# Last normalization of a graph network: one pass over all node tiles on VectorE, or five groups shared with ScalarE

### What is the reference?

```python
def _layernorm(x, axis=-1, eps=1e-05):
    m = jnp.mean(x, axis=axis, keepdims=True)
    v = jnp.var(x, axis=axis, keepdims=True)
    return (x - m) / jnp.sqrt(v + eps)

def _L3_gnn_ref(x, edge_index, W, b):
    n = x.shape[0]
    row = edge_index[0]
    col = edge_index[1]
    h = x @ W + b
    agg = jax.ops.segment_sum(h[col], row, num_segments=n)
    deg = jax.ops.segment_sum(jnp.ones((edge_index.shape[1],), dtype=h.dtype), row, num_segments=n)
    inv_deg = jnp.where(deg > 0, 1.0 / jnp.where(deg > 0, deg, 1.0), 0.0)
    return agg * inv_deg[:, None]
...
x = _layernorm(x + _L3_gnn_ref(x, edge_index, L3_gnn_W, L3_gnn_b), axis=-1)
```

### What was edited?

The 25 tiles are handled as five groups of five. VectorE adds the means and takes the statistics of one group, then does the same for the next group, and after that makes the reciprocal root and a `shift` (minus mean times reciprocal root) of the group before. ScalarE takes a square root for each group and computes `res = x3 * root + shift` for each tile by an activation with a scale column and a bias column. VectorE's last sweep is gone. SyncE's stores are unchanged, one for each group, and wait for ScalarE's count instead.

```diff
--- before.py
+++ after.py
@@ -2943,9 +2943,10 @@
     x3, res = mem.sb("x3", [P, NT, D]), mem.sb("res", [P, NT, D])
     inv, stats = mem.sb("inv", [P, NT]), mem.sb("stats", [P, NT, 6])
     mv, root = mem.sb("mv", [P, NT, 2]), mem.sb("root", [P, NT])
+    shift = mem.sb("shift", [P, NT])
     pss = [mem.ps(f"s{q}", [128, HF, 512]) for q in range(2)]
-    listed, landed, x3_in, sel_made, summed, added, var_made, root_made, made, done = (mem.sem(n) for n in (
-        "listed", "landed", "x3_in", "sel_made", "summed", "added", "var_made", "root_made", "made", "done"))
+    listed, landed, x3_in, sel_made, summed, added, var_made, root_made, made, done, shifted = (mem.sem(n) for n in (
+        "listed", "landed", "x3_in", "sel_made", "summed", "added", "var_made", "root_made", "made", "done", "shifted"))
     x_in = [mem.sem(f"x{q}") for q in range(RING)]
     vec = nc.vector
     GROUP = 5
@@ -2996,8 +2997,23 @@
 
         @block.scalar
         def _(act):
-            act.wait_ge(var_made, 1)
-            nc.scalar.activation(root[:], root[:], ACT.Sqrt).then_inc(root_made, 1)
+            def take_root(g):
+                act.wait_ge(var_made, g + 1)
+                here = root[:, g * GROUP:(g + 1) * GROUP]
+                nc.scalar.activation(here, here, ACT.Sqrt).then_inc(root_made, 1)
+
+            def norm(g):
+                act.wait_ge(shifted, g + 1)
+                for t in range(g * GROUP, (g + 1) * GROUP):
+                    last = nc.scalar.activation(res[:, t, :], x3[:, t, :], ACT.Identity, bias=shift[:, t:t + 1],
+                                                scale=root[:, t:t + 1])
+                last.then_inc(made, 1)
+
+            take_root(0)
+            for g in range(1, NT // GROUP):
+                take_root(g)
+                norm(g - 1)
+            norm(NT // GROUP - 1)
 
         @block.vector
         def _(dve):
@@ -3040,23 +3056,31 @@
             vec.reciprocal(inv[:], inv[:])
             dve.wait_ge(x3_in, 16)
             dve.drain()
-            for t in range(NT):
-                vec.scalar_tensor_tensor(x3[:, t, :], agg[:, t, 0:D], inv[:, t:t + 1], x3[:, t, :], ALU.mult, ALU.add)
-            dve.drain()
-            for t in range(NT):
-                vec.bn_stats(stats[:, t, :], x3[:, t, :])
-            dve.drain()
-            for t in range(NT):
-                vec.bn_aggr(mv[:, t, :], stats[:, t, :])
-            dve.drain()
-            vec.tensor_scalar(root[:], mv[:, :, 1], 1e-5, None, ALU.add).then_inc(var_made, 1)
-            dve.wait_ge(root_made, 1)
-            vec.reciprocal(root[:], root[:])
-            dve.drain()
-            for t in range(NT):
-                last = vec.tensor_scalar(res[:, t, :], x3[:, t, :], mv[:, t, 0:1], root[:, t:t + 1], ALU.subtract, ALU.mult)
-                if t % GROUP == GROUP - 1:
-                    last.then_inc(made, 1)
+            def add_means(g):
+                for t in range(g * GROUP, (g + 1) * GROUP):
+                    vec.scalar_tensor_tensor(x3[:, t, :], agg[:, t, 0:D], inv[:, t:t + 1], x3[:, t, :], ALU.mult, ALU.add)
+                dve.drain()
+                for t in range(g * GROUP, (g + 1) * GROUP):
+                    vec.bn_stats(stats[:, t, :], x3[:, t, :])
+                dve.drain()
+                for t in range(g * GROUP, (g + 1) * GROUP):
+                    vec.bn_aggr(mv[:, t, :], stats[:, t, :])
+                dve.drain()
+                at = slice(g * GROUP, (g + 1) * GROUP)
+                vec.tensor_scalar(root[:, at], mv[:, at, 1], 1e-5, None, ALU.add).then_inc(var_made, 1)
+
+            def make_shift(g):
+                at = slice(g * GROUP, (g + 1) * GROUP)
+                dve.wait_ge(root_made, g + 1)
+                vec.reciprocal(root[:, at], root[:, at])
+                dve.drain()
+                vec.scalar_tensor_tensor(shift[:, at], mv[:, at, 0], -1.0, root[:, at], ALU.mult, ALU.mult).then_inc(shifted, 1)
+
+            add_means(0)
+            for g in range(1, NT // GROUP):
+                add_means(g)
+                make_shift(g - 1)
+            make_shift(NT // GROUP - 1)
 
 
 def build(nc, dr):
```

### Where does the old version spend its time?

One profiled execution on the slowest core, in us unless ns is written; L12 is line 12 of the kernel. 1 busy time (PEld: TensorE's weight loads), 2 busy tenths in 40 slices (PEclk: granted clock), 3 DMA queues, 4 the chain that ended last, 5 costly groups with the idle time before them and its releaser, 6 DMA issues. The chain is left out here.

```text
span 5805.0 us, 71815 instructions
## 1 busy us (share of the span) xinstructions
PE 3909.2 (67%) x17120; PEld 2896.3 (50%) x17121; DVE 3008.5 (52%) x6900; ACT 1974.3 (34%) x4675; POOL 3564.8 (61%) x2851
## 2 busy tenths in 40 slices
PE   6699922398577778867777634444679999645553
PEld 6588821254455554445555523333357776433332
DVE  6566636621455552255555434444467888433334
ACT  0122200000466561156666212212079998200000
POOL 0244412067787763588775578885677776478884
PEclk6799965699788888978888855555789999865565
DMA  0000001333666653466664323333355555243332
GB/s 8 26 11 11 11 22 33 97 81 65 163 174 170 160 138 83 92 178 173 167 162 116 78 70 82 84 84 80 89 125 151 149 148 138 75 105 84 83 84 72
DMA packets 536310, 568.75 MB, mean 98 GB/s; under 512 B 327551, under 2 KB 419741, under 8 KB 535787
## 3 DMA queue, kind: packets, MB, share of 16 engines
q0 software_dynamic: 349600, 362.07, 25.9%
q1 hardware_dynamic: 183190, 197.61, 12.0%
q10 hardware_dynamic: 3250, 6.40, 0.4%
HBM read 470.75 MB, written 92.22 MB: 97 GB/s over the span
## 5 line engine op out<-in xcount | busy, mean ns | idle before, releaser
L1262 POOL DMA_INDIRECT sum_gx_sb<-scratch_xw,keep_k_row_step_sb x1272 | 1595.7, 1255 | 422.9 <-issue 360.7
L1375 PE MATMUL sum_a_ps<-sum_gx_sb,sum_sel_sb 125*125 125x258 f32 (+1 forms) x4320 | 1192.2, 438 | 439.6 <-ACT sum_gx_sb L1311 178.1
L1375 PEld LDWEIGHTS sum_a_ps<-sum_gx_sb,sum_sel_sb 125*125 125x125 f32 x4320 | 919.1, 238 | 627.9 <-issue 429.6
L1311 ACT ACTIVATE sum_gx_sb<-sum_gx_sb,sum_wt_sb 125x129 f32<-125x129 f32 x3312 | 981.8, 388 | 524.0 <-DVE sum_wt_sb L1504 510.2
L1169 POOL DMA_INDIRECT scratch_grouped<-keep_k_value_sb,keep_k_place_sb x400 | 481.8, 1205 | 249.7 <-issue 131.7
L2500 POOL DMA_INDIRECT filter_gx_sb<-scratch_h,keep_k_src_step_sb x424 | 529.4, 1249 | 168.9 <-issue 99.1
L2976 POOL DMA_INDIRECT source_gx_sb<-scratch_h,source_grouped_sb x424 | 528.2, 1246 | 140.4 <-issue 116.4
L2988 PE MATMUL source_s_ps<-source_gx_sb,source_sel_sb 125*125 125x257 f32 x848 | 368.8, 611 | 312.2 <-DMA source_gx_sb<-scratch_h,source_grouped_sb 311.5
L2988 PEld LDWEIGHTS source_s_ps<-source_gx_sb,source_sel_sb 125*125 125x125 f32 x848 | 245.2, 302 | 435.8 <-issue 196.5
L2562 PE MATMUL filter_ps<-filter_m_sb,filter_h_sb 128*125 128x256 f32 x1696 | 386.7, 381 | 7.2 <-DVE filter_h_sb L2632 3.7
L3016 DVE TENSOR_TENSOR keep_agg_sb<-source_s_ps,keep_agg_sb 125x257 f32 x424 | 181.0, 427 | 387.9 <-PE source_s_ps L2988 378.4
(11 more groups left out here) (515 smaller groups left out, 6758.8 us busy)
## 6 DMA issues: line engine op xcount, KB each, us to landing
scratch_hots<-sum_cuts_sb SPq DMA_DIRECT2D x108, 244.1 KB
filter_sel_sb<-scratch_hots SPq DMA_DIRECT2D x106, 244.1 KB
filter_ea_sb<-in_ea_t SPq DMA_DIRECT2D x848, 24.4 KB
sum_gx_sb<-scratch_xw,keep_k_row_step_sb POOLq DMA_INDIRECT x1272
scratch_xw<-gate_xsb_sb SPq DMA_DIRECT2D x50, 253.9 KB
scratch_xw<-attend_xsb_sb SPq DMA_DIRECT2D x25, 507.8 KB
filter_gx_sb<-scratch_h,keep_k_src_step_sb POOLq DMA_INDIRECT x424
source_gx_sb<-scratch_h,source_grouped_sb POOLq DMA_INDIRECT x424
```

Of the source, the lines that this page charges most:

```text
L1262: nc.gpsimd.indirect_dma_start(out=gx[:, q, j, :], out_offset=None, in_=table, in_offset=bass.IndirectOffsetOnAxis(ap=keep["row_step"][:, ...
L1311: last = nc.scalar.activation(here, here, ACT.Copy, scale=wt[q][:, h, j:j + 1])
L1375: last = mm(psa[b][0:P, half, 0:BF], sel[:, 0, p, j, :], gx[:, q, at, half * BF:(half + 1) * BF], **flags)
```

### How fast was the old version?

| what | value |
|---|---|
| median of three runs | 5801.5 us (5797.69 to 5801.84) |
| the profiled execution's own time | 5807.12 us |
| span of the profile | 5805.0 us |
| granted TensorE clock over the span | 0.778 |
| PE / DVE / ACT / POOL busy | 67% / 52% / 34% / 61% |
| chain that ended last, the largest line | POOL `source_gx` L2976, 7% of the span |

### What did the forecast say?

The prediction took five back-to-back stores at 121 GB/s to bound the end, set by the first store's issue. Issuing it 10.9 us earlier gave 5801.5 - 10.9 = 5790.6 us, range 5786.5 to 5796.

### What happened to the run time?

The kernel needs nearly the same time, 0.18% less.

| | before | after |
|---|---|---|
| median, 20 runs each | 5803.26 us | 5794.17 us |
| ratio (95% interval) | | 0.9982 (0.9975 to 0.9989) |
| the profiled execution's own time / span | 5807.12 / 5805.0 us | 5787.44 / 5785.3 us |
| tail: clamp of the counts to the end of the span | 52.6 us | 41.8 us |
| first store issued, us into the tail | 23.5 | 12.8 |

The account below looks back on a forecast made before the run.

Parts of the forecast that it names:

- The stores, back to back, set the end: Last stage: five stores of 3.2 MB run at a flat 121 GB/s, 26.7 us, so the first store's issue sets the end.
- The first store is issued 10.9 us earlier: First group of the last stage: its store is issued at about 5765.0 instead of 5775.84 us.
- Later groups keep up with the stores, so nothing is lost behind the first: Groups after the first: one every 5.05 us, just under the 5.3 us of a store, so stores stay back to back.
- The 8.2 us taken off VectorE give nothing more: VectorE's final arithmetic in the last stage: the 8.2 us saved there add no gain.
- No stall where Sqrt and Identity alternate: ScalarE in the last stage: no stall expected, as different functions follow each other within 0.1 us.
- that rival: ScalarE's Sqrt/Identity switches: nine stalls of 3 us put the last group at 5810, kernel about 5814 us; slower given 0.04.
- The absolute time: Whole kernel after the change: 5790.6 us, from 5801.5 less 10.9.
- faster and same were close: Whole kernel: gain right at 0.2%; faster by over 0.2% given 0.42, within 0.2% given 0.54.

### Why was the prediction right?

**The main cause.** The kernel ends when five stores of 640 KB have drained one after another, and they start when the first group of tiles is finished. Call the tail what lies between VectorE's clamp of the edge counts, the last step ahead of the changed lines, and the end of the trace. The change finishes the first group 12.8 us into the tail instead of 23.5, so the end comes 10.9 us earlier in the trace, and 10.4 us (6.4 to 14.5) in the timed ratio of 0.9982. With all arithmetic as in the changed kernel but the first store held until three groups were finished, the tail was 51.7 us against 41.8 changed and 52.6 before. The start of the stores makes the gain, not the amount of arithmetic.

**The stores, back to back, set the end.** Right: with each group stored a second time, to another tensor, the tail was 26.6 us longer than that of the changed kernel, and five stores take 26.7.

**The first store is issued 10.9 us earlier.** It was 10.7 us earlier; the prediction's own times, 5765.0 and 5775.84, are 10.8 apart. Two groups on VectorE took 9.1 us and one group's period was 4.9 us, against 9.2 and 5.05 said. Five tiles on ScalarE took 2.56 us where 2.1 to 2.5 was said: a tile with two column operands takes 585 ns, where the row of the kernel before that the estimate came from had one such operand, 250 elements and 0.51 us; the tiles start 0.49 us apart, so that the five stay close to five times that row. The first store came 12.8 us into the tail against 12.6 from that sum.

The Trainium skill, ScalarE: Activation LUTs, section What ACT_TABLE_LOAD costs, gives 186 ns + 0.833 ns per element, 93 ns for each column operand, and 93 ns of overlap with the next. By it, as an estimate, a tile of 256 elements takes 585 ns and five take 2.55 us. The trace agrees: 585 ns and 2.56 us.

**Later groups keep up with the stores, so nothing is lost behind the first.** Right, and narrowly: 4.9 us a group against 5.3 us a store. This is what ScalarE is for. In the grouped kernel with VectorE scaling the groups itself, they came 6.4 us apart, the DMA rate dipped to some 45 GB/s between stores, and the tail was 44.7 us.

**The 8.2 us taken off VectorE give nothing more.** Right: moving only the last sweep to ScalarE, without groups, made the tail 1.1 us longer (53.8 us; ratio 1.0001, 0.999 to 1.0012). Before and after alike, the last group is finished 29.9 us into the tail, while the end lies at 52.6 and 41.8.

**No stall where Sqrt and Identity alternate.** Right, but not for the reason given. The row that the prediction read showed Exp followed by Ln, another pair of functions, so it could not rule out a stall between Sqrt and Identity. The trace after does: in the first group the root ends at 5753.60 us, and the scaling starts at 5753.72, when VectorE's shift is there, and the stage's only `ACT_TABLE_LOAD` (1.28 us) lies at 5072.27, long before the tail. The price of that rival was too high as well: it counted nine switches, and ScalarE's order in the changed kernel has seven, so at 3 us each the last group would have come 21 us late and not 27.

The Trainium skill, ScalarE: Activation LUTs, section Table sets: the hidden batching unit, says that identity stands in every set of functions. By that, no table has to be loaded between it and sqrt, and the gap of 0.12 us agrees.

**The absolute time.** 5790.6 us was said and 5794.17 measured. Of the 3.6 us, 1.8 are the kernel before, which ran at 5803.26 us over 20 runs where three had given 5801.5. The other 1.8 us are the gain, 9.1 us between the medians where 10.9 was said, and lie within the interval of 6.4 to 14.5. The spread was taken too small: 4 us in the three runs at hand, 17 us in twenty of the kernel before and 19 us in twenty of the changed one. That faster and same were close was also right: the ratio of 0.9982 is a gain clear of noise and smaller than 0.2%, and its interval, 0.9975 to 0.9989, reaches to both sides of 0.2%.

### What carries over to other kernels?

Where a kernel ends in stores that run at a constant rate up to the last microsecond, look for what delays the first store, and cut the work before it into groups just fast enough to keep the stores fed; taking work away that comes after the first store gave nothing here. Compare two periods: the time in which a group is made and the time in which it is stored. The larger one sets the pace of the stores, and the advantage of an early start goes as the stores get faster: with the stores cut into 120 and 5 partitions, which brought their rate from 121 to between 198 and 311 GB/s, the changed kernel's tail was only 3.1 us shorter than the old one's (35.2 against 38.3) instead of 10.9. For a gain of a few thousandths, count from an instruction near the change to the end of the trace; whole executions of one kernel here differ by 17 to 19 us.

### What did the runs show of the hardware?

The low rate of the stores was not that of the memory or of the queue. With 125 partitions in one store, the queue held 121 GB/s, and in 6 us of it (5760 to 5766 in the changed kernel) the 16 DMA engines showed a busy share of 0.34. With the same data on the same queue as 120 and 5 partitions the kernel before moved 198 to 311 GB/s in full slices, with shares of 0.6 to 0.9 or more. More stores in flight do not explain that: with each group stored twice in the 125-partition form, the queue stayed at 121 GB/s. That this edit alone brought the kernel before to a ratio of 0.9977 (0.9968 to 0.9987) was a surprise. By the tails it is worth more than the change studied here, 14.3 us against 10.9; the timed ratios don't part the two.

The Trainium skill, DMA: Bandwidth & Descriptors, section Why a DMA increments its semaphore by 16 and not by 1, states that a transfer runs on the largest number of engines up to 16 that divides the slowest dimension of both sides; by that it is 5 for 125 and 15 for 120. The packets agree. In the tail of the kernel before:

```profile
DMA packets 3150, 3.20 MB, mean 60 GB/s; under 512 B 25, under 2 KB 3150, under 8 KB 3150
```

In that of the same kernel with each store divided (the queue's packets, MB, share of 16 engines):

```profile
q1 hardware_dynamic: 3225, 3.20, 25.2%
```

The data are 3125 rows of 1 KB. So besides them there are 25 small packets for five whole stores, 5 each, and 100 for five divided ones, 20 each, which is 15 and 5. A busy share of 5/16 is 0.31, and the trace's 0.34 is close to it and a little above. Fifteen engines at the 24 GB/s that each of five then moved would give, as an estimate by that page, 363 GB/s; the highest slice showed 311. What holds it below was not tried.

SyncE's issue instruction took 0.3 us with an empty queue, up to 0.96 us in the changed kernel, and 5.0 to 5.3 us, nearly as long as one store, where stores of 125 partitions were issued faster than they drained. A queue of pending stores holds the engine that issues them.
